# Bias added to x1 by GpSimd in the tail, clipping left out there, three more pairs of x1 kept on chip

### Which function is being tuned?

```python
def attn(x):                                  # 64 channels, 1024 points
    f = rfft(x[:, None]); corr = irfft(f * conj(f), n=L)
    weights, delay = top_k(corr, int(log(L)))           # 6 lags
    return sum_k softmax(weights)[k] * roll(x, -delay[k])

def cond2(h, W, b, coeff, mask):              # per batch
    diff = einsum('bsi,bio->bso', h, 2 * mask - 1)
    return einsum('bsi,oi->bso', h, W) + b + diff * coeff[:, None, None]

def ffn(h, w_int, w_scale, bias):             # one scale for the whole tensor
    x_scale = abs(h).max() / 127
    q = clip(round(h / x_scale), -127, 127)
    return (q @ w_int.T).bfloat16 * (x_scale * w_scale).bfloat16 + bias

x1 = x + attn(einsum('bct,bcd->bdt', x, cond_weights[itok]))
out = x1 + ffn(cond2(x1, W, b, coeff, mask), w_int, w_scale, bias)
```

### Which lines change?

GpSimd adds the bias to x1 of every pair in the tail instead of VectorE in the loop, so the bias row is built after the loop, by a load and two matmuls. The tail no longer clips. Pairs 4, 6 and 8 stay on chip, in place of y, the bias row and a part of the screening's buffers, which move into the places of h2t for pairs 15 and 14. With that the second half of the integer weights is loaded after the last linear part. ScalarE rounds six of the eight weight rows instead of four, in other steps; VectorE's low halves come in other steps too. The last pair's transposes go behind its last two differences, and warm-up matmuls go from 20 to 12. Cut to its core:

```diff
 
 
 ODD_STORED = tuple(range(3, LAST, 2))
-EVEN_STORED = (6, 8)
-LATE_STORED = (0, 1, 2, 4)
-LATE_AT = {(10, 0): 3, (12, 0): 2, (14, 0): 1, (14, 8): 0}
-ON_CHIP = (10, 12, 14)
-STORED = tuple(sorted(ODD_STORED + EVEN_STORED + LATE_STORED))
+LATE_STORED = (0, 1, 2)
+LATE_TOP = LAST - 2
+LATE_AT = {(8, 0): 2, (10, 0): 1, (12, 0): 0}
+ON_CHIP = (4, 6, 8, 10, 12, 14)
...
         x_keep = [sb(f"x_keep{i}", [P, L], F32) for i in range(len(ON_CHIP))]
-        y = sb("y", [P, L], F32)
-        bias_row = sb("bias_row", [P, L], F32)
+
+        y = over("h2t", "y", [P, L], F32, LAST * 4 * L)
+        front = (LAST - 1) * 4 * L
...
-        both = over("odd", "both", [P, 1], BF16, 32 * 8)
-
-
-        x_late = [over("h2t", f"x_late{i}", [P, L], F32, (LAST - i) * 4 * L) for i in range(len(LATE_STORED))]
+        both = over("scalars", "both", [P, 1], BF16, 32 * 8)
+
+
+        x_late = [over("h2t", f"x_late{i}", [P, L], F32, (LATE_TOP - i) * 4 * L) for i in range(len(LATE_STORED))]
         warm = over("h2t", "warm", [P, HALF], BF16, 8 * 4 * L)
...
         row = over("h2t", "row", [1, ROW], F32, 10 * 4 * L)
         ones_row = over("h2t", "ones_row", [1, P], F32, 9 * 4 * L)
-        w_words = [over("y", "w_words0", [P, KC // 2, L // 4], I32), over("bias_row", "w_words1", [P, KC // 2, L // 4], I32)]
+        w_words = [over("h2t", "w_words0", [P, KC // 2, L // 4], I32, LAST * 4 * L),
+                   over("w_lo", "w_words1", [P, KC // 2, L // 4], I32, 5 * 4 * L)]
+        last_row = over("w_lo", "last_row", [1, ROW], F32, 2 * 4 * L)
+        last_ones = over("w_lo", "last_ones", [1, P], F32, 3 * 4 * L + L)
+        bias_row = over("w_lo", "bias_row", [P, L], F32, 4 * 4 * L)
         w_bf_a = over("xs0", "w_bf_a", [P, KC // 2, L], BF16)
         w_bf_b = over("w_lo", "w_bf_b", [P, KC // 2, L], BF16, 6 * 4 * L)
         q8 = over("ring", "q8", [P, 2, KC, P], BF16)
...
                     if s == 11 and p == PAIRS - 2:
                         sp.wait_ge(x1_sb, PAIRS)
                         sp.dma_start(w_words[0][:], wqt[:, 0:KC // 2, :]).then_inc(wq_in[0], 16)
-                    if s == 1 and p == LAST:
-                        sp.wait_ge(xb_sb, PAIRS)
-                        sp.dma_start(w_words[1][:], wqt[:, KC // 2:KC, :]).then_inc(wq_in[1], 16)
 
             sp.wait_ge(last_lin, 2)
+            sp.dma_start(w_words[1][:], wqt[:, KC // 2:KC, :]).then_inc(wq_in[1], 16)
+            sp.dma_start(last_row[:], consts).then_inc(last_row_in, 16)
             sp.wait_ge(odd_stored, 16 * len(ODD_STORED))
-            sp.wait_ge(even_stored, 16 * len(EVEN_STORED))
             for i in range(len(LATE_STORED)):
                 sp.wait_ge(late_stored[i], 16)
             for i, pair in enumerate(STORED):
...
                         transpose_x1(n)
                     if s == 14 and m < PAIRS:
                         cond_y(m)
-                    if s == 13 and p == LAST:
-                        pe.wait_ge(before_last_sb, 2)
-                        pe.wait_ge(ht_sb, 2 * LAST)
-                        for half in range(2):
-                            for c in range(4):
-                                mm = pe.transpose(quarters(half)[:, c, :], h2t[:, LAST, 4 * half + c, :], eye[:])
-                            mm.then_inc(ht_mm, 1)
+
+            pe.wait_ge(before_last_sb, 2)
+            pe.wait_ge(ht_sb, 2 * LAST)
+            for half in range(2):
+                for c in range(4):
+                    mm = pe.transpose(quarters(half)[:, c, :], h2t[:, LAST, 4 * half + c, :], eye[:])
+                mm.then_inc(ht_mm, 1)
+            last_difference()
 
             bf16_row = table[:, FWD_AT:FWD_AT + QT].bitcast(BF16)
             pe.wait_ge(s_sb, B - 1)
...
                     mm = pe.matmul(lin[:, half, (k % 4) * C:(k % 4 + 1) * C], last_dif[:, k * P:(k + 1) * P],
                                    both_rows[:], start=True, stop=True)
                 mm.then_inc(last_t, 1)
-            keep_warm(20, dif[0][:, 0, :], bf16_row)
-
-            pe.wait_ge(wq_dve, 3)
-            pe.wait_ge(wq_act, 5)
+            pe.wait_ge(last_row_in, 16)
+            pe.wait_ge(last_ones_sb, 1)
+            for i in range(2):
+                mm = pe.matmul(dif[1][:, i, :], last_ones[:], last_row[:, i * HALF:(i + 1) * HALF], start=True, stop=True)
+            mm.then_inc(last_row_mm, 1)
+            keep_warm(12, dif[0][:, 0, :], bf16_row)
+
+            pe.wait_ge(wq_dve, 4)
+            pe.wait_ge(wq_act, 4)
             for pair in range(PAIRS):
                 dst, b = prod[pair % 4], pair % 2
                 if pair == 0:
...
                     continue
                 pe.wait_ge(q_sb, pair)
                 wait(pe, acc_sb, pair - 3)
+                if pair == 1:
+                    pe.wait_ge(bias_sb, 1)
                 if pair == LAST:
                     for j, cols in enumerate(LAST_PARTS):
                         if j == 2:
...
             def scaled_other_part(b):
                 act.wait_ge(sign_used, KC * b + KC)
                 r, other_rows = rows_of(b % 2), rows_of(1 - b % 2)
-                if LAST - b // 2 < len(LATE_STORED):
-                    act.wait_ge(late_stored[LAST - b // 2], 16)
+                if 0 <= LATE_TOP - b // 2 < len(LATE_STORED):
+                    act.wait_ge(late_stored[LATE_TOP - b // 2], 16)
+                if b == 2 * LAST - 2:
+                    act.wait_ge(x1_sb, PAIRS)
+                if b == 2 * LAST:
+                    act.wait_ge(wq_dve, KC // 2)
                 nc.scalar.activation(h2_of(b // 2)[r, :].rearrange("p (n c) -> p n c", n=2), dif[b % 2][other_rows],
                                      ACT.Copy, scale=const[other_rows, b:b + 1]).then_inc(dif_sb, 1)
...
 
             def store_odd(n):
-                act.wait_ge(xb_sb, n + 1)
+                act.wait_ge(x1_sb, n + 1)
                 act.dma_start(x1_dram[n], x_of(n)[:]).then_inc(odd_stored, 16)
 
-            def store_even(n):
-                act.wait_ge(xb_sb, n + 1)
-                act.dma_start(x1_dram[n], x_of(n)[:]).then_inc(even_stored, 16)
-
             def store_late(i):
-                act.wait_ge(xb_sb, LATE_STORED[i] + 1)
+                act.wait_ge(x1_sb, LATE_STORED[i] + 1)
                 act.dma_start(x1_dram[LATE_STORED[i]], x_late[i][:]).then_inc(late_stored[i], 16)
...
             act.wait_ge(row_mm, 1)
             nc.scalar.activation(const[:], dif[0][:, 1, 0:B + 1], ACT.Copy).then_inc(const_sb, 1)
             convert(0)
-            act.wait_ge(row_mm, 2)
-            nc.scalar.activation(bias_row[:].rearrange("p (n c) -> p n c", n=2), dif[1][:], ACT.Copy).then_inc(bias_sb, 1)
             convert(2)
             load_x(2)
             exponentials(0)
...
                         evac_y(m)
                     if s == 15 and n in ODD_STORED:
                         store_odd(n)
-                    if s == 15 and n in EVEN_STORED:
-                        store_even(n)
                     if (p, s) in LATE_AT:
                         store_late(LATE_AT[p, s])
-                    if p == 0 and s in (9, 12, 15):
-                        weights_high({9: 4, 12: 5, 15: 6}[s])
+                    if p == 0 and s in (15,):
+                        weights_high(7)
                     if p > 0 or s + LEAD >= SIGNS_AHEAD:
                         convert(STEPS * p + s + LEAD)
+                    if p == 0 and s in (2, 5, 8, 11, 13):
+                        weights_high({2: 2, 5: 3, 8: 4, 11: 5, 13: 6}[s])
                     if s == 0 and p == LAST:
                         side_by_side(p, 0)
                         scaled_other_part(2 * p - 1)
...
                         scaled_other_part(2 * p)
                     if p == LAST and s in (12, 13, 14):
                         act.wait_ge(last_lin, 2)
-                        integer_weights(s - 9)
+                        integer_weights(s - 8)
 
             act.wait_ge(sign_used, CHUNKS)
             nc.scalar.activation(last_dif[:, 0:HALF], dif[1][:, 0, :], ACT.Copy).then_inc(last_dif_act, 1)
-            integer_weights(6)
             integer_weights(7)
 
+            act.wait_ge(last_row_mm, 1)
+            nc.scalar.activation(bias_row[:].rearrange("p (n c) -> p n c", n=2), dif[1][:], ACT.Copy).then_inc(bias_sb, 1)
             act.wait_ge(scales, 1)
 
             def round_h2(pair):
...
 
-            def add_bias(n):
-                if n == 0:
-                    dve.wait_ge(bias_sb, 1)
-                dve.wait_ge(xt_mm, 2 * n + 2)
-                nc.vector.tensor_tensor(x_of(n)[:], x_of(n)[:], bias_row[:], ALU.add).then_inc(xb_sb, 1)
-
...
             convert(1)
             screen(0)
             make_x1(0)
+            weights_low(0)
             xt_low(0)
             convert(3)
             folds(1)
+            convert(5)
             dve.wait_ge(const_sb, 1)
             dve.wait_ge(table_in, 16)
             dve.wait_ge(eye_in, 16)
```

(115 more changed lines are left out.)

### What does the profiler show before the change?

One profiled execution on the slowest core, in us unless ns is written; L12 is line 12 of the kernel. 1 busy time (PEld: TensorE's weight loads), 2 busy tenths in 40 slices (PEclk: granted clock), 3 DMA queues, 4 the chain that ended last, 5 costly groups with the idle time before them and its releaser, 6 DMA issues.

```text
span 463.3 us, 5918 instructions
## 1 busy us (share of the span) xinstructions
PE 447.5 (97%) x2073; PEld 319.6 (69%) x2080; DVE 313.6 (68%) x473; ACT 311.2 (67%) x386; POOL 7.1 (2%) x15
## 2 busy tenths in 40 slices
PE   7987899999999999999999999999999999999996
PEld 2565687878787777777777777877787887644443
DVE  1575875757575858575767666767666575788886
ACT  2667677776767676767676776777676657565662
POOL 0210000000000000000000000000000000000000
PEclk9889899999999999999999999999999999999999
DMA  7999999999999999999999999999999996953434
GB/s 283 419 415 417 370 396 376 395 377 418 380 419 404 419 389 421 415 418 393 422 400 419 376 418 397 419 392 415 391 421 392 380 397 271 381 241 137 177 140 183
DMA packets 31117, 170.20 MB, mean 367 GB/s; under 512 B 5731, under 2 KB 6115, under 8 KB 14692
## 3 DMA queue, kind: packets, MB, share of 16 engines
q1 hardware_dynamic: 26674, 154.66, 83.0%
q10 hardware_dynamic: 4402, 15.07, 8.4%
HBM read 155.03 MB, written 14.68 MB: 366 GB/s over the span
## 4 chain that ended last, share of the span: by engine, by line
PE 79%; DMA 13%; DVE 4%; issue 2%; ACT 2%; ACTq 1%; DVEq 0%
PE dif L440 21%; DMA ring_i<-in_mask 12%; PE lin L467 10%; PE lin L468 10%; PE lin L469 10%; PE dif L594 5%; PE ab L375 5%; PE lin L594 3%; PE ab L420 3%; PE ab L413 2%; PE ab L594 2%; PE dif L366 2%; PE ab L389 1%; PE dif L578 1%; DVE w_lo L971 1%
## 5 line engine op out<-in xcount | busy, mean ns | idle before, releaser
L641 ACT ACTIVATE ring<-ring_i 128x1024 fp32r<-128x1024 int32 x161 | 163.9, 1052 | 61.4 <-DMA ring_i<-in_mask 60.6
L440 PE MATMUL dif<-ring,xs 128*128 128x512 f32 x504 | 172.2, 423 | 3.9 <-DVE ring L929 2.0
L440 PEld LDWEIGHTS dif<-ring,xs 128*128 128x128 f32 x504 | 88.2, 191 | 30.4 <-ACT ring L641 7.2
L467 PE MATMUL lin<-w_hi,xw 128*128 128x512 f32 x240 | 95.0, 396 | 2.9 <-DVE w_lo L971 2.9
L468 PE MATMUL lin<-w_lo,xw 128*128 128x512 f32 x240 | 94.8, 395 | 0.0
L469 PE MATMUL lin<-w_hi,xs 128*128 128x512 f32 x240 | 94.3, 393 | 0.0
L929 DVE TENSOR_SCALAR ring<-ring_i 128x1024 fp32r<-128x1024 int32 x95 | 65.6, 696 | 18.3 <-DMA ring_i<-in_mask 17.8
L467 PEld LDWEIGHTS lin<-w_hi,xw 128*128 128x128 f32 x240 | 45.5, 190 | 13.8 <-ACT w_hi L658 2.5
L469 PEld LDWEIGHTS lin<-w_hi,xs 128*128 128x128 f32 x240 | 45.4, 189 | 10.3
L468 PEld LDWEIGHTS lin<-w_lo,xw 128*128 128x128 f32 x240 | 45.5, 189 | 10.2
L936 DVE SCALAR_TENSOR_TENSOR h2t<-dif,const,h2t 64x1024 f32<-64x1024 f32 x31 | 39.7, 1280 | 5.2 <-ACT h2t L649 4.8
(11 more groups left out here) (150 smaller groups left out, 475.7 us busy)
## 6 DMA issues: line engine op xcount, KB each, us to landing
ring_i<-in_mask SPq DMA_DIRECT2D x128, 1024.0 KB, 9.9
back<-x_scratch SPq DMA_DIRECT2D x12, 512.0 KB, 9.4
out<-back SPq DMA_DIRECT2D x12, 512.0 KB, 2.6
w_raw<-in_w2t SPq DMA_DIRECT2D x8, 512.0 KB, 11.2
x_odd<-in_x ACTq DMA_DIRECT2D x7, 512.0 KB, 7.6
x_scratch<-x_odd ACTq DMA_DIRECT2D x6, 512.0 KB, 7.4
x_keep<-in_x ACTq DMA_DIRECT2D x5, 512.0 KB, 8.0
x_late<-in_x ACTq DMA_DIRECT2D x4, 512.0 KB, 7.4
```

The costliest lines, as they stand in the source:

```text
L440: mm = pe.matmul(dif[par][:, i, :], lhs, ring[:, t % R, i * HALF:(i + 1) * HALF], start=(c == 0), stop=(c == KC - 1))
L467: pe.matmul(lin[:, i, :], xw[:, k, :], w_hi[:, k, cols], start=(k == 0), stop=False)
L641: nc.scalar.activation(ring[:, t % R, :], ring_i[:, t % R, :], ACT.Copy, scale=2.0, bias=-1.0)\
```

### How fast was the old version?

| What | Before |
| --- | --- |
| median of three executions | 466.0 us |
| the profiled execution: time, span | 465.07 us, 463.3 us |
| busy: TensorE, VectorE, ScalarE, GpSimd | 97%, 68%, 67%, 2% of the span |
| mean granted clock of TensorE, whole run | 0.987 of full speed |
| 100 to 200 us: TensorE, VectorE, ScalarE busy; DMA | 100.00, 64.80, 72.08 us; 407 GB/s |
| 40 to 50 us: TensorE, VectorE, ScalarE busy; granted clock | 6.74, 5.73, 7.33 us of 10; 0.94 |
| 420 to 430 us: TensorE, VectorE, ScalarE, GpSimd busy | 9.95, 8.67, 6.18, 0.00 us of 10 |
| moved by DMA in all | 170.20 MB, mean 367 GB/s |

### What did the forecast say?

The prediction took TensorE to set the pace, without gaps from about 50 to 392 us and at 3.45 us a pair in the tail. Its terms, -4 - 1 + 1.5 + 1, gave about -2.5 us: 463.5 us, range 457.5 to 470.

### What happened to the run time?

The edit cost 6.1% of the run time.

The kernel after took 492.42 us (median of five executions, 492.08 to 493.14), the kernel before 464.7 us in the same comparison. The ratio is 1.0608, with a 95% interval from 1.0572 to 1.0644: 28 us slower. The profiled span grew from 463.3 to 491.2 us.

What follows compares the result with a forecast made beforehand.

Steps and rivals of the forecast that it cites:

- The additions on GpSimd: Tail: GpSimd's sixteen additions stay off the path while each is under 3.45 us; 1 us allowed as loss.
- the way to the other side: Tail: GpSimd's additions and VectorE shut each other out, about 4.0 us a pair for ten or more, 471 us; no separate chance.
- The stretch before the tail: Between loop and tail: about 1 us won ahead of the last transposes; 1.5 us lost to later casts, copy and bias row.
- The start: Kernel start: rounding weight rows 6 and 7 ahead of sign conversions wins 4 us in waits and slow matmuls.
- The waits for the low halves of the weights: Start: TensorE's 2.12 and 0.80 us waits for weight rows 6 and 7; 2.5 us counted as won.
- slow matmuls behind the waits: Start: TensorE's first matmul after the waits takes 0.77 us where 0.39 is usual; 1.5 us counted as won.
- From there to the end of the linear part: About 50 to 392 us: TensorE runs without gaps, its work there unchanged; nothing taken as won.
- The clipping: Tail: 0.69 us a pair goes from VectorE, which shortens only the first pair.

### Why was the prediction wrong?

I forecast 463.5 us within 457.5 to 470, no change within 1% the likeliest; the kernel took 492.42 us, 6% slower.

**The additions on GpSimd: off the path, 1 us. This is the step that failed, and the main cause.** I reasoned that sixteen additions are harmless while each stays under the 3.45 us that TensorE needs for a pair, and took the length of one from a GpSimd cast (1.04 us alone, 1.97 us beside VectorE). With the additions left out, the same kernel took 469.89 us instead of 492.42: they cost 22.5 us. No addition of GpSimd is waited for in the kernel after; GpSimd holds VectorE off. Beside it VectorE's conversion took 2.82 us instead of 0.69, its scaling 2.57 instead of 0.48, its addition of x1 3.25 instead of 1.23; each ended 0.3 to 1.1 us after a GpSimd addition had ended (2.34 us long where VectorE was idle), and then GpSimd had its next turn. So a pair cost three turns of GpSimd and what VectorE does between them, 8.52 us, until the sixteen were done: the conversions at 413.37 and 455.01 us, five pairs apart, lie 41.6 us apart instead of 5 x 3.45 = 17.3 us. Of these 24.4 us, 21.9 us are left at the end, as VectorE then does two pairs in 2.25 us each. With additions of the same size whose result nobody used and nobody waited for, a pair still cost 7.16 us; with each addition cut into four, the conversion took 1.21 us. Both show mutual exclusion by whole instructions, and not a dependency or a shared rate.

The Trainium skill, page "SBUF — State Buffer", section "Who interferes with whom", says that VectorE and GpSimd share a pair of ports by a lock that is held for a whole instruction, and that a VectorE instruction contends for it in a two-port mode or with two SBUF inputs. The trace agrees: the conversion and the scaling, of one input each, and the addition of two inputs were all held off, by 2.0 to 2.1 us each. That the lock on these ports is what held them is the page's account; the runs show the turns, and no run shows the ports or the modes. The Trainium skill, page "GPSIMD Engine Reference", section "Engine selection", puts a two-input elementwise operation on GpSimd at about twice VectorE's time. The trace agrees with that too: 2.34 us against 1.23 us for 128x1024 FP32 results (one of VectorE's two inputs is BF16), so the one-input cast was the wrong row to go by.

I did name this as the way to the other side, with 4.0 us a pair for ten pairs and 471 us, which lay outside my own range. The mechanism was right and its size was not: I let the two engines overlap in part, so that a pair would cost 0.55 us more, and it cost 5.1 us more, for five pairs. The trace before held a warning. Beside the longer GpSimd cast (25.52 to 27.49 us) stood these two instructions of VectorE:

```profile
25.38 1.22 DVE L971 TENSOR_TENSOR w_lo<-w_raw,w_hi 128x1024 fp32r<-128x1024 f32 x1
26.51 1.53 DVE L929 TENSOR_SCALAR ring<-ring_i 128x1024 fp32r<-128x1024 int32 x1
```

The sign conversion, which usually takes 0.70 us, took 1.53 us and ended 0.55 us after the cast; the cast took 1.97 us instead of 1.04 and ended 0.89 us after the subtraction. Each had let the other finish, so the 1.97 us I went by held a wait of its own. Whole turns at the cast's 1.04 us and VectorE's own 2.40 us give 3 x 1.04 + 2.40 = 5.5 us a pair, already above 3.45. With the addition's 2.34 us, which only the trace after shows, the same sum gives 9.4 us, 0.9 us more than measured.

**The stretch before the tail: 1 us won and 1.5 us lost; it was 8.7 us lost.** I had seen that ScalarE's casts would come later and its copy of the last difference behind them, but priced the bundle at 1.5 us. TensorE stood 3.63 us for the copy, and the clock fell to half of full speed meanwhile, so that the sixteen small matmuls took 3.65 us (2.05 us before) and the bias row's four pieces 3.78 us (1.98 us at full clock). With the copy put ahead of the casts in the kernel without additions, the time fell from 469.89 to 461.81 us, and the stretch took 12.6 us, 0.9 us more than in the kernel before, near the 0.5 us of the forecast. So the mis-sized term is the copy behind casts that wait for a late load: of the 7.56 us by which the first product then came earlier, 4.39 are the later start of the small matmuls and 3.2 the slower matmuls from there on. That the standing brought the clock down is not shown: with the copy first it fell too, for three microseconds right behind the small matmuls and the bias row, though TensorE had been busy throughout from 390 us on.

**The start: 4 us won; 1.5 us.** The waits for the low halves of the weights (2.9 us) went as forecast, but TensorE waited for signs instead, 4.3 and 1.9 us in all where it had been 1.4 and 1.8 us, so that its waits from 18 to 62 us add up to 6.8 us, and to 6.6 us before. What failed here: I took these waits as won, and others came in their place. I had also counted 1.5 us for slow matmuls behind the waits; the granted clock was 0.94 and 0.89 of full speed from 40 to 50 and from 50 to 60 us before, and 0.89 and 0.94 after, so that no gain of this kind shows there. The DMA share was 1.01 to 1.03 from 10 to 50 us in both kernels, so I read it as the masks setting the pace there, which no run tried. What the 1.5 us came from isn't shown. From there to the end of the linear part another 1.3 us were won, where I had taken nothing; the cause of that wasn't tried either.

**The clipping: worth nothing in the tail.** This held: without it and without GpSimd's additions the tail took 59.62 us, with it 59.55 us, as TensorE sets the pace there.

### What carries over to other kernels?

Before work goes from VectorE to GpSimd, ask not whether GpSimd has time, but which VectorE instructions will run beside it: here the conversion, the scaling and the addition of VectorE each waited for one whole GpSimd instruction, so while GpSimd has work, a pair takes three turns of GpSimd and what VectorE does between them (3 x 2.2 + 1.9 = 8.5 us), and the price is what that exceeds the pair's 3.45 us. Additions cut into four brought a pair from 8.52 to 3.67 and then 4.35 us, but still left the kernel at 483.45 us. A step that one engine can't start without, such as a copy that TensorE waits for, goes ahead of work in the same queue that waits for a late load. And look at the granted clock behind such a gap: here 3.63 us of standing were followed by small matmuls that took 3.65 us instead of 2.05 at half clock, and that time comes on top of the gap's.

### What was not expected of the hardware?

GpSimd's addition of a tile to itself took 1.88 us, that of two tiles 2.34 us, both 128x1024 FP32 and with VectorE idle. Between the end of ScalarE's copy of the bias row and GpSimd's first addition lay 4.1 us in the kernel after (405.90 to 409.99), 4.3 us with each addition cut into four and 5.5 us with additions that nobody used, for which the profile names no wait; it was the first such instruction behind the reduction over partitions. With the additions in four these 4.3 us stand in the chain of work that ended last; what they cost in the kernel after, no run tried. The Trainium skill, page "GPSIMD Engine Reference", section "Instruction dispatch", says that the first call of a freshly loaded function pays a load of about 6 us that the profile doesn't show. The gaps here are of that kind in place, and shorter; no run shows whether this is the cause, and it stays open.
